# Routing without the second sort, paired attend products, twelve gathers ahead and four weight pairs loaded a stage earlier

**Profile.** How to read it: one execution, slowest core, us unless ns; L and a number is a source line. 1 busy time by engine, 2 the same in 40 slices (tenths; PEclk the granted TensorE clock), 3 DMA queues, 4 the chain that set the end, 5 groups by cost and what they waited for, 6 DMA issues and landing times. The chain is left out here.

```text
span 4079.8 us, 67139 instructions
## 1 busy us (share of the span) xinstructions
PE 3751.6 (92%) x26121; PEld 2061.4 (51%) x26121; DVE 2312.2 (57%) x3250; ACT 2060.4 (51%) x3708; POOL 1679.5 (41%) x1620
## 2 busy tenths in 40 slices
PE   8769976889999999999999999999999999999854
PEld 5433333556644665446654566446654466545522
DVE  5664556568723876248842687228862488434542
ACT  4545544557732775337733577327753377433422
POOL 1420322167711775137730577117751377300035
PEclk9989988999999999999999999999999999999878
DMA  1012000111110110101120111101111011100298
GB/s 66 1 45 89 0 1 11 51 52 30 31 64 16 27 32 21 64 23 30 30 76 0 31 31 32 65 13 29 30 23 64 20 30 31 35 21 11 67 292 255
DMA packets 97225, 187.73 MB, mean 46 GB/s; under 512 B 14104, under 2 KB 48656, under 8 KB 95888
## 3 DMA queue, kind: packets, MB, share of 16 engines
q1 hardware_dynamic: 88704, 171.38, 13.9%
q0 software_dynamic: 6144, 9.44, 1.1%
q10 hardware_dynamic: 2064, 2.62, 0.2%
HBM read 112.45 MB, written 22.19 MB: 33 GB/s over the span
## 5 line engine op out<-in xcount | busy, mean ns | idle before, releaser
L1739 PE MATMUL PS<-locw,X 128*128 128x512 f32 x2304 | 1056.2, 595 | 19.1 <-DVE locm L1964 10.2
L2027 POOL TENSOR_TENSOR locm<-locm 128x512 f32<-128x512 f32 x384 | 489.4, 1274 | 504.8 <-DVE locm L1964 504.4
L1739 PEld LDWEIGHTS PS<-locw,X 128*128 128x128 f32 x2304 | 408.4, 190 | 415.6 <-issue 339.8
L2037 POOL TENSOR_TENSOR locm<-locm,locrn 128x512 f32<-128x512 f32 x384 | 393.1, 1045 | 366.8 <-ACT locrn L1861 366.8
L1962 DVE TENSOR_TENSOR locm<-PS,loctab 128x512 f32<-128x512 f32 x384 | 265.4, 691 | 325.7 <-ACT locsq L1851 325.2
L2044 POOL TENSOR_TENSOR locpr<-locpr,locrs 128x512 f32<-128x512 f32 x384 | 391.7, 1041 | 130.0 <-DVE locrs L1991 114.0
L2152 PE MATMUL PS<-locxn,locw 128*128 128x512 f32 x960 | 417.2, 593 | 0.0
L1895 ACT ACTIVATE locva<-PS 128x512 f32<-128x512 f32 x192 | 115.1, 600 | 429.5 <-issue 389.9
L2152 PEld LDWEIGHTS PS<-locxn,locw 128*128 128x128 f32 x960 | 181.4, 190 | 233.0 <-issue 231.3
L2281 DVE SCALAR_TENSOR_TENSOR loch<-PS,locvec,locgl 128x512 f32<-128x512 f32 x144 | 107.9, 749 | 325.4 <-PE PS L2152 260.0
L1964 DVE TENSOR_TENSOR locm<-PS,loctab 128x512 f32<-128x512 f32 x384 | 261.0, 680 | 0.0
(11 more groups left out here) (334 smaller groups left out, 6386.2 us busy)
## 6 DMA issues: line engine op xcount, KB each, us to landing
locve<-locva SPq DMA_DIRECT2D x372, 128.0 KB, 2.3
locw<-in_L2f_wqkv SPq DMA_DIRECT2D x36, 512.0 KB, 9.6
BIG<-in_L3f_gu SPq DMA_DIRECT2D x16, 768.0 KB, 5.9
moe_sums<-none SPq DMA_DIRECT2D x2, 4352.0 KB, 18.7
locw<-in_L2f_w SPq DMA_DIRECT2D x6, 1386.0 KB
BIG<-moe_sums SPq DMA_DIRECT2D x16, 512.0 KB, 9.6
moewp<-in_L3f_gu SPq DMA_DIRECT2D x10, 768.0 KB, 6.8
loctab<-in_L2f_tabs SPq DMA_DIRECT2D x6, 1024.0 KB, 12.4
```

What stands on the lines that cost most here:

```text
L1739: mm = pe.matmul(PS[:, o % 2, :], k.X[:, j, at - j:at - j + P], W[:, j, col:col + G], start=j == 0, stop=j == KD - 1)
L2027: pool.tensor_tensor(M1[:, j, :], M1[:, j, :], M2[:, x, :], ALU.add).then_inc(s.paired, 1)
L2037: pool.tensor_tensor(heads(M1[:, j, :]), heads(M1[:, j, :]), RN[:, i, x, :].unsqueeze(2).to_broadcast([P, 8, HD]), ALU.mult).then_inc(s.re ...
```

**Old kernel.**

| what | before |
|---|---|
| device time, median of 3 | 4087.66 us |
| the profiled execution: its own time, its span | 4081.63 us, 4079.8 us |
| TensorE busy, over the span | 3751.6 us (92%) |
| VectorE, ScalarE, GpSimd busy | 57%, 51%, 41% |
| TensorE busy from 2270 to 2470 us (local transformer) | 198.87 of 200.00 us, granted clock 1.00 |
| TensorE busy from 3890 to 3914 us (second sort) | 0.95 of 24.00 us |
| DMA share and rate from 3800 to 3850 us | 0.01 and below, 2 GB/s at most |
| DMA share and rate from 3870 to 3890 us | 0.98, 335 GB/s |
| DMA share and rate from 3890 to 3914 us | 0.95, 292 GB/s |
| DMA share and rate from 3937 to 3960 us | 1.06, 332 GB/s |
| DMA share and rate from 4000 to 4020 us | 1.00, 282 GB/s |

**Task.**

```python
# L2 feed-forward part: 6 layers of windowed attention, 16 heads of 64, windows of 64 keys (own and previous)
for i in range(6):
    x = attn_layer(shift_tokens(x), Wqkv[i], q_scale[i], k_scale[i], Wo[i]) + x
    x = ffn_layer(shift_tokens(x), ...) + x
# attn_layer: sim = q @ k.T * 8, masked; attn = softmax(sim); out = attn @ v, per window and head

# L3: cross attention, then 64 experts, the best 8 of each token, at most 64 tokens for an expert
logits = x @ gate_w.T
probs = softmax(logits)
topk_p, topk_i = top_k(probs, 8)
topk_p = topk_p / topk_p.sum(-1, keepdims=True)
pos = rank of the token among those that chose the same expert      # kept while pos < 64
g = silu(dispatch @ w_gate.T); u = dispatch @ w_up.T; y = (g * u) @ w_down.T    # 64 x 64 rows
out = sum over the token's 8 experts of y * topk_p * (pos < 64);   x = x + out
```

**Patch.** In the local transformer the attend products of two halves run together, behind the scores of every second half. For this the values of the first 8 heads get three buffers instead of two. In the mixture of experts the layernorm joins the block of the routing; the logits are made with experts on partitions (weights: the gate; moving: 512 tokens), copied and turned back; the weights of the chosen experts are worked out on GpSimd; the second sort becomes one maximum of one sorted list with the other in reverse. The first four weight pairs are loaded in the cross attention, and there are twelve buffers for gathered rows instead of eight.

```diff
+def early_pairs(k, io):
+    def load(sp):
+        for e in range(4):
+            load_pair(sp, io, k.BIG[:, 8 * T - (e + 1) * PER:8 * T - e * PER], e, k.pair_loaded[e])
+    return load, lambda pool: None, lambda dve, n: None
...
+VB = (3, 2)
...
                             scores(u)
-                            if u >= 2:
+                            if i and n:
+                                attend(u - 3)
                                 attend(u - 2)
...
-                            if u >= 3:
-                                out(u - 3)
+                            if u >= 4:
+                                out(u - 4)
...
-    WB, XB, YB = 14, 8, 8
+    XB, YB = 12, 8
...
+            stage_layernorm(nc, k, k.X, within=block, room=FIVE)
...
                 sp.dma_start(TABLE[:, :], io["L3f_table"]).then_inc(s.table, 16)
-                for e in range(WB - 7):
+                sp.wait_ge(k.ln.xn, normed + NG)
+                for e in range(4, WB - 7):
                     load(e)
...
-                for e in range(WB - 5, WB - 1):
+                for e in range(WB - 5, WB - 3):
                     load(e)
-                sp.wait_ge(s.listed, 1)
-                load(WB - 1)
+                for i in range(3):
+                    sp.wait_ge(s.xe, i + 1)
+                    load(WB - 3 + i)
...
+                def expert_logits(g):
+                    pe.wait_ge(k.ln.xn, normed + g + 1)
+                    for c in range(KD):
+                        mm = pe.matmul(PS[0:NE, 4 + g, :], k.gate[:, c, :], k.XN[:, c, g * G:(g + 1) * G],
+                                       start=c == 0, stop=c == KD - 1)
+                    mm.then_inc(s.expert_logits, 1)
+                def turn_logits(g):
+                    pe.wait_ge(s.expert_rows, g + 1)
+                    for t in range(TG):
+                        n = g % 2 * TG + t
+                        mm = pe.transpose(PS[:, g // 2, n * NE:(n + 1) * NE], TURNED[:, g, t * P:(t + 1) * P], k.ident[0:NE, 0:NE])
...
-                for n in range(NT):
-                    for c in range(KD):
-                        mm = pe.matmul(PS[:, n // 8, n % 8 * NE:(n % 8 + 1) * NE], k.XN[:, c, n * P:(n + 1) * P], k.gate[:, c, :],
-                                       start=c == 0, stop=c == KD - 1)
...
+                pool.tensor_scalar(weights, chosen, 0.0, None, ALU.is_lt).then_inc(s.pool_steps, 1)
+                pool.wait_ge(s.pool_steps, 1)
+                pool.tensor_tensor(weights, weights, tiles(E), ALU.mult).then_inc(s.pool_steps, 1)
+                pool.wait_ge(s.inverse, 1)
+                pool.wait_ge(s.pool_steps, 2)
+                pool.tensor_tensor(weights, weights, TS[:, :].unsqueeze(2).to_broadcast([P, NT, NE]), ALU.mult).then_inc(s.weighted, 1)
...
-                step(dve.tensor_copy(REP, PS[:, 6:8, :].rearrange("p a n -> p (a n)")))
-                done()
-                held = (REP, V1)
+                held = (PS[:, 6:8, :].rearrange("p a n -> p (a n)"), V1, CODE)
...
-                for r in range(8):
-                    now, then = (held[0] if r == 0 else held[1 + r % 2]), held[1 + (r + 1) % 2]
-                    step(dve.max(SORTED[0:CAP, 8 * r:8 * r + 8], now))
-                    done()
-                    if r < 7:
-                        step(dve.match_replace(then, SORTED[0:CAP, 8 * r:8 * r + 8], now, -1.0))
-                        done()
-                dve.tensor_copy(SORTED[0:CAP, CAP:2 * CAP], SORTED[0:CAP, 0:CAP]).then_inc(s.sorted, 1)
+                for x in range(2):
+                    op = dve.tensor_tensor(SORTED[:, x * CAP:(x + 1) * CAP], LIST[0:CAP, :], PS[0:CAP, 0, 0:CAP][:, ::-1], ALU.max)
+                op.then_inc(s.sorted, 1)
```

More of the change, by code:

```diff
@@ L1 @@
-from contextlib import ExitStack
+from contextlib import ExitStack, nullcontext
 import numpy as np
@@ L65, in stage_load @@
     k.moe_zeroed = sem("moe_zeroed")
+    k.pair_loaded = [sem(f"moe_pair_loaded{i}") for i in range(WB)]
     k.bit_sum, k.bit_mean, k.bit_scale = sb("bit_sum", [P, 6]), sb("bit_mean", [P, 3]), sb("bit_scale", [P, 3])
@@ L116, in _, with stage_layernorm @@
             pool.memset(k.meanw[:, :], 1.0 / D)
-def stage_layernorm(nc, k, src, dest=None, beside=None):
+def stage_layernorm(nc, k, src, dest=None, beside=None, within=None, room=None):
     s, base, PS = k.ln, k.ln.n, k.PS
@@ L124, in stage_layernorm @@
         sb, _ = pool_of(nc, ctx)
[L125 to L128, removed]
+        if room is None:
+            room = sb(f"lnroom{k.uid()}", [P, 6 * T])
+        XS, RS = (room[:, i * T:(i + 1) * T].rearrange("p (g n) -> p g n", g=NG) for i in (0, 5))
+        XC, SQ = (room[:, i * T:(i + 2) * T].rearrange("p (g c n) -> p g c n", g=NG, c=KD) for i in (1, 3))
         def cols(x, g):
@@ L135, in out_cols @@
             return k.XN[:, :, g * G:(g + 1) * G] if dest is None else cols(dest, g)
-        with nc.Block() as block:
+        with (nullcontext(within) if within else nc.Block()) as block:
             @block.sync
@@ L227, with load_pair @@
 HB = 4
+def early_pairs(k, io):
[3 more added lines that the diff above has]
+    return load, lambda pool: None, lambda dve, n: None
+def load_pair(sp, io, w, e, loaded):
+    gu, down = 4 * KD * INTER, 2 * IM * D
+    sp.dma_start(w[:, 0:gu], io["L3f_gu"][e:e + 1, :, :].rearrange("a p n -> p (a n)")).then_inc(loaded, 16)
+    sp.dma_start(w[0:IR, gu:gu + down], io["L3f_down"][e:e + 1, :, :].rearrange("a p n -> p (a n)")).then_inc(loaded, 16)
 def stage_xattn(nc, k, io, pre, beside=None):
@@ L1610, in stage_local_transformer @@
     ))
-    s.own_rows, s.next_rows = ([[sem(f"loc_{n}{i}{y}") for y in range(2)] for i in range(2)] for n in ("own_rows", "next_rows"))
+    s.own_rows, s.next_rows = ([[sem(f"loc_{n}{i}{y}") for y in range(VB[i])] for i in range(2)] for n in ("own_rows", "next_rows"))
     OT = k.BIG[:, :].rearrange("p (c t) -> p c t", c=CH)
@@ L1678, in stage_local_transformer @@
                 KT = [sa(f"lockt{y}_{layer}", [P, CH, WIN + P]) for y in range(2)]
-                VA = [sa(f"locva{y}_{layer}", [P, NH, HD]) for y in range(2)]
-                VE = [sa(f"locve{y}_{layer}", [P, NH, HD]) for y in range(2)]
+                VA = [[sa(f"locva{i}{y}_{layer}", [P, 8, HD]) for y in range(VB[i])] for i in range(2)]
+                VE = [[sa(f"locve{i}{y}_{layer}", [P, 8, HD]) for y in range(VB[i])] for i in range(2)]
                 NM = sa(f"locnm_{layer}", [P, 2, 8])
@@ L1698, in probs_turn, with own_count, next_count @@
                     return 4 * HALVES * layer + (4 * u + 6 if u < HALVES - 2 else 2 * HALVES + 2 * u) + x
[L1700 to L1704, removed]
+                def own_count(n, i):
+                    y = n % VB[i]
+                    return 16 * (len(range(y, TILES, VB[i])) * layer + n // VB[i])
+                def next_count(n, i):
+                    y = n % VB[i]
+                    return 16 * (len(range(y, TILES - 1, VB[i])) * layer + n // VB[i])
                 def heads(x):
@@ L1785, in attend @@
                                 pe.wait_ge(s.out, HALVES * layer + u - 1)
-                            pe.wait_ge(s.own_rows[i][n % 2], own_count(n) + 16)
+                            pe.wait_ge(s.own_rows[i][n % VB[i]], own_count(n, i) + 16)
                             if n:
-                                pe.wait_ge(s.next_rows[i][1 - n % 2], next_count(n - 1) + 16)
+                                pe.wait_ge(s.next_rows[i][(n - 1) % VB[i]], next_count(n - 1, i) + 16)
                             for t in range(4):
-                                for w, v in ((0, VE[n % 2]), (1, VA[n % 2])):
+                                for w, v in ((0, VE[i][n % VB[i]]), (1, VA[i][n % VB[i]])):
                                     for r in range(2):
                                         mm = pe.matmul(PS[r * HD:(r + 1) * HD, 6 + u % 2, t * P + w * WIN:t * P + (w + 1) * WIN],
-                                                       v[:, 8 * i + 2 * t + r, :],
+                                                       v[:, 2 * t + r, :],
                                                        PT[:, 2 * (u % 2) + r, t * P + w * WIN:t * P + (w + 1) * WIN], start=True, stop=True)
@@ L1890, in value @@
                             act.wait_ge(s.projected, 6 * TILES * layer + 6 * n + 3 * i + 3)
[L1891 to L1895, removed]
+                            if n >= VB[i]:
+                                act.wait_ge(s.attended, HALVES * layer + 2 * (n - VB[i]) + i + 1)
+                                act.wait_ge(s.own_rows[i][n % VB[i]], own_count(n, i))
+                                act.wait_ge(s.next_rows[i][n % VB[i]], next_count(n, i))
+                            act.activation(VA[i][n % VB[i]][:, :, :], heads(PS[:, (3 * i + 2) % 2, :]), ACT.Copy).then_inc(s.values, 1)
                         def out(u):
@@ L1939, in _ @@
                                 turned_probs(u - 2, 1)
+                        out(HALVES - 4)
```

(91 more changed lines are left out.)

23 lines of the change are left out of this document (7 added, 16 removed).

**After the run.** Run time stayed within half a per cent, down by 0.42%.

The change takes the kernel from 4085.55 us to 4068.03 us (medians of fifteen runs each). The ratio is 0.9958, with a 95% interval from 0.9944 to 0.9971: 17.5 us, or 0.4%, less. The profiled execution has a span of 4066.2 us, where the kernel before had 4079.8 us.

A forecast was written before the change was run, and what follows sets the result against it. It took a hardly resting TensorE to bound the local transformer, and the chain of routing, gathers and adding writes the experts. Savings of 6 us and 27 us made 33 us: 4055 us, between 4036 and 4074 us, chance of faster 0.78.

The forecast's parts named there:

- Running the attend products of two halves together saves 6 us: Local transformer: one exit from the attend products saved per join, 0.07 us for each of 15 joins in 6 layers.
- The first gather comes 22 us earlier, the first adding write 25 us: Experts' routing: logits 11 us, merge 7 us, dropped copy and moved weights about 3 us, barrier 1 us; then shorter gathers.
- The term for the merge of the two sorted lists: Experts' routing: the merge from 3903.92 to 3911.29 us shrinks to two maxima of about 0.23 us, 7 us less.
- The 32 adding writes, which begin earlier, also take 2 us less from first to last: Experts' end: 113.4 us of writes with DMA engines full; opposing terms cancel down to 2 us more gained.
- two terms: Experts' weight loads: four early pairs (4.6 MB, some 15 us) only just make up for 22 us less routing time.
- The twelve gathers ahead: Experts, first gather to first adding write: 18.6 us before; twelve gathers at the pace of eight take some 16 us.
- The sum, 33 us: Whole kernel: 27 us from the experts and 6 us from the local transformer, giving 4055 us.
- The slower side, that the second attend product of a join holds up ScalarE: Local transformer: each of 90 joins loses 1.09 us, 98 us in all, kernel 4159 us; chance of slower 0.04.
- Loading four pairs in the cross attention costs nothing there: Cross attention: the prediction gave no term for any cost of the four early weight pairs (4.6 MB) there.

**Why the prediction was right in its direction and twice too large in its size.**

The main cause of the measured outcome is that the end of the expert stage was set by adding writes that land slowly while the 16 DMA engines are full of weight loads, and that wait for each other in two chains, and not by the routing. The routing became 17.7 us shorter (first gather 57.8 us after the start of the stage's layernorm instead of 75.5 us), and the last pair's weighted rows were made 16.4 us earlier, but the stretch from the first to the last adding write grew from 113.4 to 124.9 us. With seven eighths of the later weight loads taken away, that stretch fell to 97.0 us and the kernel to 4041.4 us. With the early four pairs loaded in the stage again and the whole shorter routing kept, the last write stood at 212.5 us of the stage, where the kernel before had 207.5 us, and the kernel took 4077.2 us, a ratio of 0.9975 that the faster local transformer alone accounts for: with the same bytes to load in the stage, the shorter routing brought nothing that can be seen.

- *Running the attend products of two halves together saves 6 us: the mechanism was right, the term somewhat small.* The six layers fell from 2869.2 to 2860.1 us, and with the products apart again they took 2868.6 us (and the kernel 4077.0 us). That is 9.1 us over 90 joins, 0.10 us each where 0.07 us was taken: the scores hand over to the transposes without a loss that can be seen. In the stretch of the trace after 2304 us a join saves 0.16 us; why it is less over whole layers is not shown. The page "TensorEngine Tiling (Array Packing)" of the Trainium skill says under "Key Properties" that changing the tiling mode drains the engine; the trace agrees in part, in that the 0.22 us before the transposes are now met once for two halves, but the change from the 64x64 scores to the 128x128 transposes shows no such gap (1.04 us from start to start, as against 1.03 us from the scores to the attend products before).
- *The first gather comes 22 us earlier, the first adding write 25 us: mis-sized.* From the start of the stage they came 17.7 and 19.0 us earlier. The logits were not hidden beside the layernorm: TensorE works through them behind it, 8.2 us in the chain, where 2.5 us were estimated. And two VectorE operations that make the sort's codes took 2.18 us instead of 1.29 us, beside the GpSimd operation that now runs with them. The term for the merge of the two sorted lists held: 7.4 us became 0.35 us.
- *The 32 adding writes, which begin earlier, also take 2 us less from first to last: this step failed.* They took 11.5 us more. The prediction saw the DMA engines full and yet let two terms cancel, the four pairs taken out of the stage and the 22 us in which the loads no longer run. Had it taken the stage by its full engines, the shorter routing would have been worth nothing and only the four pairs would have counted, an estimated 15 us (4.6 MB at some 300 GB/s). Taking these four loads out was worth 12.5 to 14.8 us of the last write and 9.2 us of the median. But that sum too would have been too large: the stage as a whole gained 7.5 us in the profile (last write at 200.0 us instead of 207.5 us), and 9.8 us in a second execution with the same stage. The last weight load did start 14.3 us earlier, as a count of bytes would have it; the writes fell behind it. The twelve gathers ahead, which the prediction had put at 3 us of the first write, did nothing for it: with eight it came at 75.2 us of the stage and with twelve at 75.1 us, and the kernel took 4060.4 us with eight, a ratio of 0.9951.
- *The sum, 33 us.* The six layers' 9.1 us and the stage's 7.5 to 9.8 us make 17 to 19 us, and the medians show 17.5 us. The two profiled executions as wholes differ by 13.6 us, as the parts outside those two ran 3 us longer in the one after. That the time still fell into the stated range is partly luck: the layers gave 3 us more than their term and so covered some of what the stage gave less.
- *The slower side, that the second attend product of a join holds up ScalarE.* It did not come about: TensorE's four largest waits there, from 1640 to 3640 us, add up to 19.6 us after and 21.7 us before.
- *Loading four pairs in the cross attention costs nothing there, which the prediction took without a term: this held as far as can be seen.* From its first load to the first operation of the next stage the cross attention took 143.0 and 144.0 us in two executions without them and 139.1 to 145.6 us in six with them.

Full engines alone do not explain everything: with four tables for the adding writes instead of two, at a DMA share of 1.07, the last write came at 188.3 us of the stage, some 10 us earlier than after. Nor do two chains alone, as with two tables and an eighth of the later weight loads the stretch of writes fell to 97.0 us. Both act together. The page "DMA: Bandwidth & Descriptors" of the Trainium skill states, under "Issuing engines are not separate DMA queues", that transfers started by different engines "ultimately run on the same 16 DMA engines and interleave with each other"; the trace agrees, as loads started by SyncE stretched adding writes started by GpSimd from 3.8 us to some 10 us.

What stays open: the kernel with the four pairs in the stage ended its writes 5 us later than the kernel before, with equal bytes. Two executions differ by 2.3 us and its profiled execution was the longest of ten, so only a part of it may be real. Its last weight load started 7.3 us earlier than before (176.3 instead of 183.6 us of the stage) and its last weighted rows were made 1.5 us earlier (200.3 instead of 201.8 us); only the adding writes ended later. This fits loads that run further ahead, once the gathers no longer hold TensorE back, and crowd the writes, but that was not tested by itself.

**What to carry to other kernels.**

Where the DMA engines are full over a stage, as here, shortening a chain of compute ahead of it may only move the wait; count the bytes of the stage first, and move bytes out of it or give the waiting transfers more chains. A wait that shrinks on one engine, here the first adding write's 8.01 us for its products, which became 1.44 us, has to be looked for on the next transfers before it is booked as a gain. On the full TensorE of this kernel, fewer switches between kinds of products were worth a tenth of a microsecond each.

**What the runs showed of the hardware that had not been expected.**

- An adding write of 128 rows of 1 KB landed in 3.8 us once the weight loads had ended, and in 7.9 to 10.8 us at the eight places of the chain, up to 3993 us, where they streamed beside it. With up to four in flight instead of two the median landing was 14.3 us instead of 6.7 us.
- Two VectorE operations of 128 x 512 with two inputs in SBUF took 2.18 us beside a GpSimd operation that read SBUF for 2.79 us, and 1.29 us without it. The page "SBUF — State Buffer" of the Trainium skill says under "Who interferes with whom" that a VectorE instruction with two SBUF inputs contends with a GpSimd instruction that reads SBUF, and that contention on the shared ports is an exclusive lock. The trace agrees with the contention; but the two started 0.01 us behind the GpSimd operation and the later of them ended 0.6 us before it did, so by the profile, whose spans on GpSimd are rough, they were slowed by two thirds and not blocked, and the measurement decides.
